# A four-layer graph kernel: score columns from matmuls of other stages, W0 + I, a doubled x3, two buffers for two tensors, two sums on GpSimd

## The edit

Layer 2: the projection's weights get two more columns (W a_src and W a_dst), so that the projection of 130 columns brings both score terms as columns; the row is made from its column by four transpositions of a column that is broadcast. Layer 3: the identity is added to W0, the residual sum is gone, and the layer norm reads PSUM. Layer 4: both score columns are formed on VectorE, the row again by transposing; mean and variance come from these columns through two small matmuls. x3 is stored doubled, so that tanh alone stands for the sigmoid (the layer norm takes away the rest, with its epsilon times four); the -1 of the elu is dropped for the same reason. The projection's output and x3 have two buffers each. The sums x2pre and x4pre are made on GpSimd. All lists have a new order, lags reach 5, and the loop holds two ticks.

```diff
+        scaled = wide("scaled", [2, N])
+        x3N = [work[:, i].rearrange("p (t d) -> p t d", t=NT) for i in (8, 9)]
+        gatN = [tile(f"gatN{i}", [NT, D + 2]) for i in range(2)]
         yN, sgN, x4pre = wide("yN", [NT, D]), wide("sgN", [NT, D]), wide("x4pre", [NT, D])
 
 
...
+                        turn[0] = (odd + lag) % 2
...
+            deepest = max(lag for stage, lag, *args in order)
+            first = deepest + 3 + (B - deepest - 3) % 2
+            for t in range(first):
+                tick(t, t % 2)
+            with eng.Fori(first, B, 2) as t:
+                tick(t, first % 2)
+                tick(t + 1, (first + 1) % 2)
+            for t in range(B, B + deepest):
+                tick(t, t % 2)
...
-                wait(pe, x1_copied, b + 1)
-                mm(A2[:, :], wa_dst_rows[:, :], x1T[:, :], start=True, stop=True).then_inc(near_ready, 1)
+                for t in range(NT):
+                    last = nc.tensor.transpose(A2[:, t * P:(t + 1) * P],
+                                               of_graph(gatN)[:, t, D + 1:D + 2].to_broadcast([P, P]), ident)
...
-                for t in range(NT):
-                    last = mm(A1[:, t * D:(t + 1) * D], x1T[:, t * P:(t + 1) * P], k["w_gat"],
-                            start=True, stop=True)
+                wait(pe, probs_copied, b * NT - 1)
+                for t in range(NT):
+                    psum = A1[:, t * (D + 2):(t + 1) * (D + 2)] if t < NT - 1 else B1[:, 0:D + 2]
+                    last = mm(psum, x1T[:, t * P:(t + 1) * P], w_ext[:, :], start=True, stop=True)
...
-            def x3_turn(b):
-                wait(pe, norm_done[2], b + 1)
-                transposes(B1, flat_(x3N)).then_inc(x3_turned, 1)
...
+            def pair_means(b):
+
+                wait(pe, pq_cols_ready, b + 1)
                 wait(pe, tanh_ready, b)
-                mm(C0[:, :], a_ij_rows[:, :], x3T[:, :], start=True, stop=True).then_inc(pq_ready, 1)
+                mm(C0[:, 0:2 * NT], mean_of[:, :], pq_cols[:, :, :].rearrange("p t k -> p (t k)"), start=True,
+                   stop=True).then_inc(pair_means_ready, 1)
...
-                mm(C1[:, :], a_i_rows[:, :], x3T[:, :], start=True, stop=True).then_inc(p_ready, 1)
+                for t in range(NT):
+                    last = nc.tensor.transpose(C1[:, t * P:(t + 1) * P],
+                                               pq_cols[:, t, 0:1].to_broadcast([P, P]), ident)
...
-            ticks(pe, ((twice, 3), (x1_turn, 0), (attend, 1, 0), (near_row, 0), (gather, 4), (attend, 1, 1),
-                  (attend, 1, 2), (attend, 1, 3), (x2_turn, 2), (x3_turn, 3), (project, 0),
-                  (adj_square, 0), (pair_mixed, 3), (once, 2), (pair_sums, 3), (pair_row, 3),
-                  (prob_turns, 0), (weigh, 2), (prob_turn_2, 0), (prob_turn_3, 0)))
+            ticks(pe, ((prob_turns, 2), (prob_turn_2, 2), (twice, 4), (prob_turn_3, 2), (project, 1),
+                   (attend, 2, 0), (attend, 2, 1), (attend, 2, 2), (near_row, 1), (attend, 2, 3),
+                   (gather, 5), (once, 3), (pair_means, 4), (x2_turn, 3), (pair_row, 4),
+                   (pair_sums, 4), (adj_square, 1), (x1_turn, 0), (weigh, 3)))
...
-                copy(gatN[:, :, :], tiles(A1)).then_inc(projection_copied, 1)
...
+                copy(of_graph(gatN)[:, 0:NT - 1, :],
+                     A1[:, 0:(NT - 1) * (D + 2)].rearrange("p (t d) -> p t d", t=NT - 1))
+                copy(of_graph(gatN)[:, NT - 1, :], B1[:, 0:D + 2]).then_inc(projection_copied, 1)
...
-                nc.scalar.activation(sgN[:, :, :], tiles(C0), ACT.Tanh, scale=0.5).then_inc(tanh_ready, 1)
-                wait(act, tanh_ready, b + 1)
-                nc.scalar.activation(sgN[:, :, :], sgN[:, :, :], ACT.Copy, scale=0.5,
-                    bias=0.5).then_inc(sigmoid_ready, 1)
...
-            ticks(act, ((prob_cols, 1, 3), (edge_exp, 4, 2), (edge_exp, 4, 3), (x1_cols, 0), (shares, 4),
-                   (x2_high, 2), (sigmoid, 4), (line_exps, 0, 0), (line_exps, 0, 1), (x3_cols, 3),
-                   (line_exps, 0, 2), (elu_relu, 1), (line_exps, 0, 3), (adj2_rows, 0), (elu_exp, 1),
-                   (x2_cols, 2), (u_cols, 2), (normed, 3, 0), (projected, 0), (normed, 3, 1),
-                   (prob_cols, 0, 0), (normed, 3, 2), (normed, 3, 3), (prob_cols, 0, 1), (g_rows, 2),
-                   (normalise, 4, 3), (edge_exp, 3, 0), (prob_cols, 0, 2), (edge_exp, 3, 1)))
+                nc.scalar.activation(sgN[:, :, :], tiles(C0), ACT.Tanh, scale=0.25).then_inc(tanh_ready, 1)
+
+            ticks(act, ((normed, 4, 2), (normed, 4, 3), (x1_cols, 0), (prob_cols, 1, 0), (prob_cols, 1, 1),
+                   (edge_exp, 4, 0), (prob_cols, 1, 2), (prob_cols, 1, 3), (edge_exp, 4, 1),
+                   (edge_exp, 4, 2), (adj2_rows, 1), (edge_exp, 4, 3), (projected, 0),
+                   (shares, 4), (normalise, 5, 3), (x2_high, 2), (elu_relu, 1), (elu_exp, 1),
+                   (line_exps, 0, 0), (sigmoid, 4), (line_exps, 0, 1), (u_cols, 2), (x2_cols, 2),
+                   (line_exps, 0, 2), (line_exps, 0, 3), (normed, 3, 0), (normed, 3, 1),
+                   (g_rows, 2)))
...
-            cp(w_cheb[:, D:2 * D], cheb[:, 0])
+            tt(w_cheb[:, D:2 * D], cheb[:, 0], ident, ALU.add)
...
-                return (tile_of(one(b)), tile_of(x2pre), tile_of(x3pre), tile_of(x4pre))[i]
+                return (tile_of(one(b)), tile_of(x2pre), chebyshev_tile, tile_of(x4pre))[i]
...
+                    done = ts(var_eps[i][:, :], spread, LN_EPS, 0.25, ALU.add, ALU.mult)
...
-            def own_terms(b):
...
-                for t in range(NT):
-                    last = nc.vector.tensor_tensor_reduce(product[:, 0, t, :], x1N[:, t, :],
-                            wa_src_row[:, :], 1.0, 0.0,
-                                                          ALU.mult, ALU.add, own[:, t:t + 1])
-                last.then_inc(own_ready, 1)
...
-                wait(dve, elu_ready, b + 1)
-                stt(x2pre[:, :, :], rl[:, :, :], -1.0, one(b), ALU.add, ALU.add).then_inc(x2pre_ready, 1)
...
-            def y_residual(b):
...
-                    last = tt(x3pre[:, two, :], psum[:, :].rearrange("p (t k d) -> p t k d", t=2, k=2)[:,
-                            :, 1, :],
-                              x2N[:, two, :], ALU.add)
...
-                nc.vector.bn_stats(e_stats[:, :], C0[:, :]).then_inc(pair_stats_ready, 1)
...
+            def pair_spread(b):
+
+                c = Chain(dve, spread_chain, 2, b)
+                wait(dve, pair_means_ready, b + 1)
+                wait(dve, pair_sums_ready, b)
+                c.link(nc.vector.tensor_reduce(pq_mean[:, :], C0[:, 0:2 * NT].rearrange("p (t k) -> p k t", k=2),
+                                               mybir.AxisListType.X, ALU.add))
+                c.link(tt(pq_dev[:, :, :], pq_cols[:, :, :], pq_mean[:, :].unsqueeze(1).to_broadcast([P, NT, 2]),
+                          ALU.subtract))
+                c.close()
+                stt(pq_dev2[:, :, :], pq_dev[:, :, :], 1.0, pq_dev[:, :, :], ALU.mult, ALU.mult,
+                    accum_out=pq_squares[:, :]).then_inc(pair_squares_ready, 1)
...
+            def pair_terms(b, q):
...
+                for t in range(NT):
+                    last = nc.vector.tensor_tensor_reduce(product[:, q, t, :], of_graph(x3N)[:, t, :],
+                            (a_i_row, a_j_row)[q][:, :], 1.0, 0.0, ALU.mult, ALU.add, pq_cols[:, t, q:q + 1])
+                if q == 1:
+                    last.then_inc(pq_cols_ready, 1)
...
-            def sigmoid_residual(b):
-                wait(dve, sigmoid_ready, b + 1)
-                wait(dve, norm_done[3], b)
-                tt(x4pre[:, :, :], sgN[:, :, :], x3N[:, :, :], ALU.add).then_inc(x4pre_ready, 1)
-
-            ticks(dve, ((own_terms, 0), (last_group, 0, 0), (column_inverse, 4), (y_residual, 3),
-                   (moments_of, 3, 2), (normalise, 2, 1), (scores, 0), (shifts, 0), (last_group, 0, 1),
-                   (sigmoid_residual, 4), (normalise, 3, 2), (probabilities, 0, 0), (last_group, 0, 2),
-                   (q_terms, 3), (probabilities, 0, 1), (last_group, 0, 3), (moments_of, 4, 3),
-                   (pair_moments, 3), (probabilities, 0, 2), (pair_variance, 3), (probabilities, 0, 3),
-                   (last_group, 0, 4), (column_terms, 3), (last_group, 1, 6), (elu_residual, 1),
-                   (edge_scores, 3, 0), (edge_scores, 3, 1), (centres, 4, 3), (row_inverse, 0),
-                   (last_group, 0, 5), (edge_scores, 3, 2), (edge_scores, 3, 3), (leaky, 3, 0),
-                   (column_shifts, 3), (leaky, 3, 1), (leaky, 3, 2), (leaky, 3, 3), (moments_of, 1, 1)))
+            ticks(dve, ((normalise, 4, 2), (pair_terms, 4, 0), (last_group, 1, 1), (pair_terms, 4, 1),
+                   (probabilities, 1, 0), (pair_spread, 4), (last_group, 1, 2),
+                   (probabilities, 1, 1), (last_group, 1, 3), (pair_variance, 4),
```

(130 more changed lines are left out.)

58 lines of the change are left out of this document (24 added, 34 removed).

## The program it belongs to

```python
h = x @ W                                       # layer 2: attention
e = leaky_relu((h @ a_src)[:, :, None] + (h @ a_dst)[:, None, :])
e = where(adj + I == 0, -1e9, e)
x = layernorm(x + elu(softmax(e) @ h))
# layer 3: sum over k of (adj^k x) @ W_k, adj given twice, so x @ W0 + (adj x) @ W1' + adj^2 (...)
x = layernorm(x + y)
e = (x @ a_i)[:, :, None] + (x @ a_j)[:, None, :]   # layer 4
e = (e - mean(e)) * rsqrt(var(e) + 1e-14) * adj + adj  # mean, var over the whole N x N
e = where(e >= 0, e, 0.2 * e)
x = layernorm(x + sigmoid(softmax(e, axis=1) @ x))
```

## Where the time went without the edit

| | before |
|---|---|
| median of 3 launches | 1047.35 us (1047.34 to 1050.47) |
| profiled execution | 1045.44 us |
| its span | 1043.6 us |
| PE busy | 964.0 us (92%) |
| VectorE (DVE) busy | 856.7 us (82%) |
| ScalarE (ACT) busy | 708.4 us (68%) |
| GpSimd (POOL) busy | 100.6 us (10%) |
| first transposition of the second stage | at 553.64 us |

### Its profile

How to read it: one execution, slowest core, us unless ns; L and a number is a source line. 1 busy time by engine, 2 the same in 40 slices (tenths; PEclk the granted TensorE clock), 3 DMA queues, 4 the chain that set the end, 5 groups by cost and what they waited for, 6 DMA issues and landing times.

```text
span 1043.6 us, 17071 instructions
## 1 busy us (share of the span) xinstructions
PE 964.0 (92%) x5206; PEld 794.6 (76%) x5206; DVE 856.7 (82%) x2706; ACT 708.4 (68%) x1367; POOL 100.6 (10%) x100
## 2 busy tenths in 40 slices
PE   4999999999999999999987889999999999998772
PEld 3888888888888888888864578888888888887652
DVE  5788888888888888888887659888888999986653
ACT  3666666666666666666654658888888888886544
POOL 0000000000000000000001011111222222222100
PEclk9999999999999999999998999999999999999986
DMA  8000010000000000000000000000000000000000
GB/s 327 1 0 0 0 31 11 0 1 0 20 21 0 0 0 20 31 1 0 0 0 21 11 11 11 22 20 20 20 20 20 20 20 20 20 10 11 11 10 21
DMA packets 8525, 20.42 MB, mean 20 GB/s; under 512 B 944, under 2 KB 944, under 8 KB 7984
## 3 DMA queue, kind: packets, MB, share of 16 engines
q1 hardware_dynamic: 8496, 20.06, 5.2%
HBM read 11.67 MB, written 4.19 MB: 15 GB/s over the span
## 4 chain that ended last, share of the span: by engine, by line
PE 58%; issue 16%; ACT 13%; DVE 9%; POOL 3%; DMA 1%; ACTq 0%; POOLq 0%; DVEq 0%; SPq 0%
PE bank L327 7%; PE bank L328 7%; PE bank L330 7%; PE bank L359 5%; PE bank L361 5%; PE bank L360 5%; PE bank L335 4%; PE bank L320 3%; PE bank L322 3%; PE bank L321 3%; ACT edge L692 3%; ACT scaled L685 2%; DVE x2N L837 1%; PE bank L416 1%; PE bank L535 1%
## 5 line engine op out<-in xcount | busy, mean ns | idle before, releaser
L327 PE MATMUL bank<-adjT_hi,hN 128*128 128x512 f32 x384 | 157.9, 411 | 11.1 <-DVE adjT_lo L724 11.1
L328 PE MATMUL bank<-adjT_lo,hN 128*128 128x512 f32 x384 | 151.2, 394 | 0.0
L1081 POOL TENSOR_TENSOR rstd<-var_eps,minus_half 128x4 f32<-128x4 f32 x64 | 66.7, 1042 | 777.4 <-DVE var_eps L815 777.4
L577 ACT ACTIVATE work<-bank,bias_r 128x512 f32<-128x512 f32 x80 | 55.2, 690 | 108.2 <-PE bank L361 108.2
L330 PE MATMUL bank<-adjT_hi,hN 128*128 128x512 f32 x384 | 103.1, 390 | 0.0
L327 PEld LDWEIGHTS bank<-adjT_hi,hN 128*128 128x128 f32 x384 | 73.2, 191 | 29.5 <-issue 14.7
L328 PEld LDWEIGHTS bank<-adjT_lo,hN 128*128 128x128 f32 x384 | 73.1, 190 | 18.7 <-issue 3.9
L548 ACT ACTIVATE mT_hi<-bank 128x512 fp32r<-128x512 f32 x80 | 47.9, 599 | 57.0 <-PE bank L330 57.0
L330 PEld LDWEIGHTS bank<-adjT_hi,hN 128*128 128x128 f32 x384 | 72.4, 188 | 15.2
L535 PEld LDWEIGHTS bank<-yN,edge 128*128 128x128 f32 x512 | 63.0, 204 | 27.4 <-ACT yN L698 27.4
L535 PE MATMUL bank<-yN,edge 128*128 128x128 f32 x512 | 66.0, 291 | 15.4 <-ACT yN L698 15.0
(11 more groups left out here) (170 smaller groups left out, 2434.6 us busy)
## 6 DMA issues: line engine op xcount, KB each, us to landing
state<-x_tr SPq DMA_DIRECT2D x16, 256.0 KB, 2.7
x1N<-x_all SPq DMA_DIRECT2D x16, 256.0 KB, 2.3
out<-x_all SPq DMA_DIRECT2D x16, 256.0 KB, 2.0
x_all<-x_nat SPq DMA_DIRECT2D x3, 1024.0 KB, 14.9
adjT<-adj_tr SPq DMA_DIRECT2D x2, 512.0 KB, 5.7
edge<-adj_nat SPq DMA_DIRECT2D x1, 1024.0 KB, 11.1
x_all<-x_nat SPq DMA_DIRECT2D x1, 768.0 KB, 8.8
work<-temp_pack SPq DMA_DIRECT2D x1, 512.0 KB, 9.1
```

The source lines that it names most:

```text
L327: mm(psum, xN_hi[:, j, :], aT_hi[:, j, :], start=(j == 0), stop=False)
L328: mm(psum, xN_hi[:, j, :], aT_lo[:, j, :], start=False, stop=False)
L1081: nc.gpsimd.tensor_tensor(rstd[i][:, :], var_eps[i][:, :], minus_half[:, :], ALU.pow).then_inc(rstd_ready[i], 1)
```

## Expected

The prediction took TensorE to bound the tick, VectorE close behind, before and after the change. From 1047 us it took 27 us for full ticks and 4 us for the ends, giving 1016 us, range 1000 to 1036 us.

## On the chip

The kernel now needs 3.3% less time.

| | before | after |
|---|---|---|
| median of the launches beside each other | 1048.27 us | 1013.66 us |
| ratio, 95% interval | | 0.9672 [0.9639, 0.9705] |
| profiled execution, its span | 1045.44, 1043.6 us | 1014.40, 1012.6 us |
| PE, VectorE, ScalarE, GpSimd busy | 964.0, 856.7, 708.4, 100.6 us | 924.9, 846.8, 694.0, 141.4 us |
| one tick between two tanh passes | 26.20 us | 24.44 to 25.90 us |

What follows compares the result with a forecast made beforehand.

Steps and rivals of the forecast that it cites:

- TensorE loses 2.9 us of work a tick: Second stage, TensorE: score products and turning of x3 go, transpositions and small matmuls come in; net 2.9 us a tick.
- VectorE loses 2.5 us a tick: Second stage, VectorE: residual sums and 512-column statistics go, 0.7 us of small arithmetic comes; net about 2.5 us a tick.
- counted the GpSimd sums as free: Two residual sums moved to GpSimd, 1.28 us each, some 8 us of a tick there; deeper lags hide their length.
- The tick falls to 23.7 us, bounded by TensorE: Repeated tick of the second stage: from 26.2 to 23.7 us, bounded by TensorE with VectorE close behind.
- 11 full ticks bring 27 us: Middle of the second stage: 11 of 20 tick-times are full and gain 2.5 us each, 27 us.
- The ends bring 4 us: Unfull ticks at both ends: 1 us each over nine, but one more of them; put at 4 us gained.
- The feared case: In-order lists with new waits stall TensorE over 3 us a tick, plus one more fill tick: about 1060 us; slower 0.07.

## Review

### Why the prediction was right, and where its sum was not

The forecast was 1016 us within 1000 to 1036 us; measured were 1013.66 us against 1048.27 us, 34.6 us less. The measured gain has two parts of about the same size. The first is that work left both TensorE and VectorE in the repeated tick of the second stage, which fell from 26.20 to about 24.5 us: 15.6 of the 31.0 us between the two profiled spans lie in eleven full ticks. The other 15.4 us lie at the ends, 12.7 of them in the drain, where the chain from one graph to the next became shorter.

That the relief of both engines was needed is shown by putting back each alone. With three 512-column products a tick back on TensorE as dummies (2.7 us of its time) the kernel took 1042.2 us: 28.5 of the 34.6 us were lost again, and the tick was 26.07 us. With 2.45 us of dummy work a tick back on VectorE it took 1049.2 us, as much as before the change (1.0003 [0.9989, 1.0018]), and the tick was 26.9 us. Moving two residual sums to GpSimd is no part of the gain: with both back on VectorE the kernel took 999.9 us, so the move costs 13.8 us. The new order of the lists, the deeper lags and the second buffers came with the rest and were not tried by themselves.

- **TensorE loses 2.9 us of work a tick: right.** Of a tick of 24.44 us TensorE waits 2.2 us, so it works for about 22.2 us; before it was 26.2 less 0.9, 25.3 us. That is 3.1 us (3.0 by its busy time, 25.26 and 22.24 us).
- **VectorE loses 2.5 us a tick: wrong, and the step that failed.** Its busy time was 89.70 us in 100 us of the old kernel, 23.5 us a tick, and is 93.09 us in 97.51 us of the new one, 23.4 us a tick. The work did go (without the stalls it would be 20.7 us), but a VectorE instruction with two operands in SBUF that meets a GpSimd instruction on 128x512 elements of 1.27 to 1.29 us takes until that one is over, or longer: 0.29 became 1.41 us, 0.69 became 1.68 us beside the two sums, and 0.16 became 0.72 us beside the subtraction that GpSimd had before, 2.6 us a tick. The forecast counted the GpSimd sums as free because GpSimd was idle.
- **The tick falls to 23.7 us, bounded by TensorE: wrong.** It is 24.46 us, and VectorE sets it more than TensorE does: 2.45 us more there made it 2.4 us longer, 2.7 us more on TensorE only 1.6 us. With the two sums cut to one of 128 features it is 22.51 us, with both on VectorE 23.33 us. So the forecast tick was nearer to that of a kernel with the sums left on VectorE.
- **11 full ticks bring 27 us: over by 11 us.** They brought 15.6 us: 1.74 us a tick would be 19.1 us, and three ticks of 25 to 26 us in the loop took 3.1 us of it back (the last section).
- **The ends bring 4 us: under by 11 us.** They brought 15.4 us: 3.5 us in the fill, 12.7 in the drain, less 0.8 us of a later start. In the last ticks no engine is full (from the twelfth tanh on TensorE is busy for 64.3 of 99.7 us, and was for 76.5 of 112.4 us); a chain of single steps sets the time, and the change took links out of it. The chain of the kernel before that ended last, near the end (start, length), holds among others these links between one gather (the product behind layer 4's softmax) and the next:

```profile
1012.75 1.13 PE bank L335 x4
1013.88 0.02 issue
1013.90 0.61 ACT x3T L548
1014.51 0.04 issue
1014.55 2.09 PE bank L519 x2
1016.64 0.02 issue
1016.67 0.70 DVE e_stats L1005
```

The same chain after the change, from the tanh to the variance:

```profile
982.98 0.61 ACT sgN L726
983.59 0.14 issue
983.72 0.37 PE bank L532 x2
984.12 0.18 DVE pq_mean L1013
984.32 0.63 DVE pq_dev L1015
```

Turning x3, copying it, multiplying it and reading statistics off 512 columns took from 1012.75 to 1017.37, 4.6 us; the small matmul and the small reductions take about 1.2 us, and 0.63 us of that is again an instruction beside GpSimd's sum. From the start of the tanh to that of the variance the chain took 8.8 us (1009.50 to 1018.34) and takes 2.6 us (982.98 to 985.62). From the start of one gather to the next it was 25.3 us (1003.99 to 1029.33) and is 20.6 us (976.25 to 996.85). The granted clock was 0.50, the level of 1.2 GHz, from 1012.7 to 1029.3 us of the kernel before, and a 512-column product took 2.09 us there, against 1.10 us at a clock of 1.00 (at 730.07 us); so a product taken away there was worth nearly twice as much. That the shorter chain is what made the drain shorter is read from these two chains and was not tried; nor was how the 12.7 us divide between the links, or where the 3.5 us of the fill come from.

So the total was right by luck, with two errors of 11 us that cancel: the full ticks, taken too large above all because the stalls were left out, and the ends, above all the drain, taken too small. The feared case, stalls of over 3 us a tick on TensorE and a longer fill with 1060 us, did not come: TensorE's waits grew from 0.9 to 2.2 us a tick, and the fill became shorter.

The Trainium skill states the mechanism in "SBUF — State Buffer", section "Who interferes with whom": a VectorE instruction with two SBUF inputs contends with a GpSimd instruction that reads SBUF, since its second input comes through the shared read interface. This case agrees for the sums and the subtraction: only instructions with two inputs in SBUF grew, the score pass with an operand in PSUM kept 0.68 us beside a GpSimd instruction of 1.28 us, and the lengths went back to 288 and 687 ns with the sums gone from GpSimd. It also shows a limit: beside the inverse roots on 128x4 elements, 1.39 us long, two such passes took 1.29 us together, as long as ever. "GPSIMD Engine Reference" of the Trainium skill, section "Engine selection", puts two-input operations at about twice VectorE's time; here 1.27 to 1.29 against 0.69 us.

### What to carry to other kernels

An operation moved from VectorE to an idle GpSimd need not be free: here VectorE, when it ran two-input SBUF work meanwhile, was held for 1.0 and 1.1 us by sums of 1.27 and 1.29 us, where a sum of its own holds it 0.61 us (x2pre starts at 675.43 us and the next instruction at 676.05 us with the sums on VectorE). Beside a pass that reads PSUM the GpSimd instruction cost nothing, so that is where to put it. Look for it by comparing the mean length of one form with the same form elsewhere. In a software pipeline with two engines near full, work has to go from both. And the ends of the pipeline are reckoned apart, by the chain from one item to the next, not by ticks.

### What was not expected of the hardware

The granted clock of TensorE fell twice inside the steady stretch, where before it stood at 1.00 through all of it. Windows of one tick each, four of them, of the kernel after (length, busy times of the engines, then the granted clock as the third number from the end):

```profile
762.81:788.49 25.68, 23.69 (x170) 22.12 (x169) 23.12 (x109) 21.21 (x51) 7.86 (x7) 0.93 0.05 20
788.49:812.99 24.50, 22.24 (x170) 20.65 (x169) 23.01 (x107) 21.28 (x51) 7.88 (x7) 1.00 0.06 21
812.99:838.02 25.03, 22.27 (x170) 20.68 (x169) 23.96 (x109) 21.28 (x51) 7.84 (x7) 1.00 0.05 21
...
862.52:888.42 25.90, 23.86 (x170) 22.23 (x169) 23.35 (x109) 21.49 (x51) 7.83 (x7) 0.93 0.05 20
```

In the tick from 862.52 us TensorE waited 2.0 us for the score columns, and right after that, from 866.23 us, four transpositions took 1.10 instead of 0.64 us, the look of the 1.2 GHz level (granted clock 0.53 from 866.2 to 869.8 us); it was over by 869.8 us, and the tick is 1.4 us longer than its neighbours of 24.50 us. Not all of that is the clock. The tick from 812.99 us had the same wait of 2.0 us without a fall, and is 0.53 us longer than its neighbours. The loop holds two ticks, and just ahead of each of the three long ticks VectorE reaches the loop's branch (761.38, 811.56 and 861.09 us), after which it stands for 0.4 us; one tick earlier it does not:

```profile
787.13 1.37 DVE L864 TENSOR_SCALAR work<-bank,moments,rstd 128x128 f32<-128x128 f32 x4
...
812.13 1.36 DVE L864 TENSOR_SCALAR work<-bank,moments,rstd 128x128 f32<-128x128 f32 x4 [0.43 <-issue]
```

The multiply-and-sums behind it, and with them the score columns, start 0.51 us later in the tick. The same alternation stands in the kernel with both sums on VectorE (24.17 after 23.50 us). In the kernel before, VectorE reaches the loop's branch once in every tick, and no cost shows: the ticks are 26.20 us, with TensorE at 96%, against 26.16 us between the two tanh passes that lie ahead of the first branch. So the branch costs some 0.5 us in every second tick, and the fall of the clock 0.7 and 0.9 us more in two ticks. With both sums on VectorE the clock was 1.00 through the steady stretch, and with one of them on GpSimd its mean was 0.98 and 0.99, which fits that the stalls bring the falls; it is one profiled launch of each. Why only these two ticks fell stays open, as does how much would come back if the subtraction that is left on GpSimd did not stand beside s_max (0.54 us a tick), which was not tried.
